# Last stage, first batch: down weights converted by ScalarE and multiplied by GpSimd instead of VectorE

## The edit

VectorE's last decode operation, fp16 codes times 2^14 times scales, is replaced by two: ScalarE writes the codes times 2^14 as fp32 into a new tile `wide`, and GpSimd multiplies `wide` by the scales into Wd. ScalarE does it for tile J - 2 in iteration J, after its two evictions of the gate unit; GpSimd does it for tile J - 2 in iteration J, after its sum of the gate unit. VectorE's next decoding now waits for ScalarE's conversion.

```diff
--- before.py
+++ after.py
@@ -1755,6 +1755,7 @@
         hT = sb("hT", [P, HT, S])
         sq = sb("sq", [P, D])
         td = [sb(f"td{i}", [P, D], I32) for i in range(2)]
+        wide = sb("wide", [P, D])
         ss = sb("ss", [P, NT])
         eps = sb("eps", [P, 1])
         warm = sb("warm", [P, 1])
@@ -1774,6 +1775,7 @@
             sem(n) for n in ("grp", "ev_a", "ev_v", "summed", "silu_done", "h_done", "down", "wd_done"))
         squared, eps_done, root2, inverted, added, last_rows = (sem(n) for n in (
             "squared", "eps_done", "root2", "inverted", "added", "last_rows"))
+        wd_bits, wd_wide = (sem(n) for n in ("wd_bits", "wd_wide"))
 
         def turned_in(J):
 
@@ -1817,6 +1819,9 @@
                     if J >= 1:
                         pool.wait_ge(h_done if w else silu_done, J)
                     nc.gpsimd.tensor_tensor(both[:, w, :], first[:, w, :], third[:, w, :], ALU.add).then_inc(summed, 1)
+                    if w == 0 and LAG <= J < LAG + JT:
+                        pool.wait_ge(wd_wide, J - LAG + 1)
+                        nc.gpsimd.tensor_tensor(Wd[:, J - LAG, :], wide[:], s_d[:, J - LAG, :], ALU.mult).then_inc(wd_done, 1)
 
             @block.tensor
             def _(pe):
@@ -1915,6 +1920,13 @@
                 def root(b, ts):
                     act.wait_ge(squared, NT * b + ts.stop)
                     nc.scalar.activation(ss[:, ts], ss[:, ts], ACT.Sqrt, bias=eps[:], scale=1.0 / D).then_inc(root2, 1)
+
+                def widen(j):
+                    half = td[0][:].bitcast(F16).rearrange("p (o w) -> p o w", w=2)[:, :, 0]
+                    act.wait_ge(wd_bits, j + 1)
+                    if j >= 1:
+                        act.wait_ge(wd_done, j)
+                    nc.scalar.activation(wide[:], half, ACT.Copy, scale=2.0 ** 14).then_inc(wd_wide, 1)
 
                 act.dma_start(s_gu16[:], ins["gate_up_scalesT"].rearrange("(j p) g -> p j g", p=P)).then_inc(scales_in, 16)
                 for t in range(NT):
@@ -1937,6 +1949,8 @@
                             if g == 0 and U >= 2:
                                 act.wait_ge(summed, U - 1)
                             nc.scalar.activation(dst[:, w, :], psQ[:, g, :], ACT.Copy, scale=s_gu[:, row, g:g + 1]).then_inc(ev_a, 1)
+                        if w == 0 and LAG <= J < LAG + JT:
+                            widen(J - LAG)
                         if w == 1 and turned_in(J):
                             high_part(*turned_in(J), 0)
                         if b >= 1 and u == 2 * LAG:
@@ -2010,16 +2024,13 @@
                 def down_codes(j):
                     w = Wd[:, j, :].bitcast(I32)
                     if j >= 1:
-                        dve.wait_ge(wd_done, j)
+                        dve.wait_ge(wd_wide, j)
                     chain.link(nc.vector.tensor_scalar(td[0][:], w, shift[:, 1:2], shift[:, 2:3], ALU.logical_shift_left, ALU.logical_shift_right))
                     chain.mark(nc.vector.tensor_scalar(td[1][:], td[0][:], 1 << 12, 3, ALU.bitwise_and, ALU.logical_shift_left))
 
                 def down_weights(j):
                     chain.wait()
-                    chain.link(nc.vector.scalar_tensor_tensor(out=td[0][:], in0=td[0][:], scalar=7 << 9, in1=td[1][:], op0=ALU.bitwise_and, op1=ALU.bitwise_or))
-                    half = td[0][:].bitcast(F16).rearrange("p (o w) -> p o w", w=2)[:, :, 0]
-                    nc.vector.scalar_tensor_tensor(out=Wd[:, j, :], in0=half, scalar=2.0 ** 14, in1=s_d[:, j, :],
-                                                   op0=ALU.mult, op1=ALU.mult).then_inc(wd_done, 1)
+                    nc.vector.scalar_tensor_tensor(out=td[0][:], in0=td[0][:], scalar=7 << 9, in1=td[1][:], op0=ALU.bitwise_and, op1=ALU.bitwise_or).then_inc(wd_bits, 1)
 
                 def add_projection(t):
                     dve.wait_ge(biased, t + 1)
```

## What the kernel has to compute

```python
def _dequant_fp4(packed_i32, scales_f16, group_size):      # 128
    out_f, in_p = packed_i32.shape
    w = packed_i32.astype(jnp.uint32)
    shifts = jnp.arange(8, dtype=jnp.uint32) * 4
    nib = w[:, :, None] >> shifts & jnp.uint32(15)
    vals = _FP4_LUT[nib.astype(jnp.int32)].reshape(out_f, in_p * 8)
    s_full = jnp.repeat(scales_f16.astype(jnp.float32).T, group_size, axis=1)
    return vals * s_full
...
w_gu = _dequant_fp4(gate_up_packed, gate_up_scales, GROUP_SIZE)   # (2816, 512)
w_down = _dequant_fp4(down_packed, down_scales, GROUP_SIZE)       # (512, 1408)
gate, up = split(einsum('bsh,oh->bso', x, w_gu))                  # 1408 each
h = silu(gate) * up
y = einsum('bsi,hi->bsh', h, w_down)
return y / sqrt(mean(y * y, axis=-1, keepdims=True) + 1e-6)       # added to x
```

## Baseline

| of the profiled execution | before |
|---|---|
| its own time / its span | 1687.02 us / 1685.2 us |
| TensorE matmul busy | 1476.6 us (88%) |
| VectorE busy | 1364.7 us (81%) |
| ScalarE busy | 931.3 us (55%) |
| GpSimd busy | 660.0 us (39%) |
| decode operations on VectorE, first and last start | 1350.3 and 1433.4 us |

### Profiler output for the unedited kernel

How to read it: one execution, slowest core, us unless ns; L and a number is a source line. 1 busy time by engine, 2 the same in 40 slices (tenths; PEclk the granted TensorE clock), 3 DMA queues, 4 the chain that set the end, 5 groups by cost and what they waited for, 6 DMA issues and landing times. The chain is left out here.

```text
span 1685.2 us, 20370 instructions
## 1 busy us (share of the span) xinstructions
PE 1476.6 (88%) x6524; PEld 612.2 (36%) x6524; DVE 1364.7 (81%) x2010; ACT 931.3 (55%) x1237; POOL 660.0 (39%) x442
## 2 busy tenths in 40 slices
PE   5898998997664887889989998999899888999998
PEld 1332433432223432433344334333433333343433
DVE  6999989989998975899877976897689499666654
ACT  3756566575336100557665765576467544556554
POOL 2999999999981613200010010000000133344333
PEclk8899998998897899879999999999999999999999
DMA  7455555455549983410001000100100400000000
GB/s 254 115 148 150 137 154 147 137 155 154 152 98 244 239 171 112 169 48 1 1 1 47 2 1 8 28 1 1 35 1 2 104 1 1 25 1 25 1 25 26
DMA packets 65256, 131.50 MB, mean 78 GB/s; under 512 B 11377, under 2 KB 11377, under 8 KB 64385
## 3 DMA queue, kind: packets, MB, share of 16 engines
q1 hardware_dynamic: 53104, 104.07, 21.6%
q0 software_dynamic: 7168, 25.17, 6.5%
q10 hardware_dynamic: 4880, 0.95, 0.3%
HBM read 134.11 MB, written 12.85 MB: 87 GB/s over the span
## 5 line engine op out<-in xcount | busy, mean ns | idle before, releaser
L1628 DVE TENSOR_REDUCE att_mx<-att_ring 128x1 f32<-128x512 f32 x512 | 322.2, 683 | 40.7 <-PE att_ring L1236 35.2
L372 POOL TENSOR_TENSOR ssm_dBu<-ssm_du,ssm_BC 128x1024 f32<-128x1024 f32 x128 | 304.6, 2386 | 17.4 <-DVE ssm_du L408 17.4
L1453 ACT ACTIVATE att_Pr<-att_psT 128x1024 f32<-128x1024 f32 x256 | 249.0, 1023 | 87.1 <-PE att_psT L1262 83.9
L267 PE MATMUL ssm_psY<-ssm_hC,ident 128*128 128x512 f32 x512 | 255.3, 629 | 35.9 <-POOL ssm_hC L379 18.4
L336 ACT ACTIVATE ssm_dA<-ssm_delta,ssm_negA 128x512 f32<-128x512 f32 x256 | 165.3, 682 | 165.4 <-DVE ssm_hC L428 164.0
L1819 POOL TENSOR_TENSOR mlp_both<-mlp_first,mlp_third 128x512 f32<-128x512 f32 x88 | 126.6, 1439 | 219.6 <-ACT mlp_first L1939 102.3
L2053 DVE SCALAR_TENSOR_TENSOR mlp_first<-mlp_psQ,mlp_s_gu,mlp_first 128x512 f32<-128x512 f32 x176 | 131.6, 748 | 98.5 <-ACT mlp_first L1939 88.3
L473 DVE TENSOR_TENSOR_SCAN ssm_dA<-ssm_dA,ssm_dBu 128x512 f32<-128x512 f32 x148 | 178.3, 1217 | 17.1 <-ACT ssm_dA L336 13.7
L1236 PE MATMUL att_ring<-att_KT,att_QT 64*128 64x512 f16 x512 | 167.2, 390 | 12.6 <-DVE att_mx L1628 5.1
L267 PEld LDWEIGHTS ssm_psY<-ssm_hC,ident 128*128 128x128 f32 x512 | 96.1, 198 | 186.2 <-issue 91.1
L1872 PE MATMUL mlp_psD<-mlp_Wd,mlp_hT 128*128 128x512 f32 x352 | 160.2, 599 | 2.9 <-DVE X L2000 2.9
(11 more groups left out here) (286 smaller groups left out, 2291.6 us busy)
## 6 DMA issues: line engine op xcount, KB each, us to landing
ssm_BC<-bc_rows SPq DMA_DIRECT2D x128, 512.0 KB, 4.8
moe_W<-in_masksT POOLq DMA_DIRECT2D x32, 512.0 KB, 9.1
late_words<-in_gate_upT SPq DMA_DIRECT2D x32, 176.0 KB, 3.9
X<-in_x SPq DMA_DIRECT2D x4, 1024.0 KB, 10.9
rows<-moe_XP SPq DMA_DIRECT2D x4, 1024.0 KB, 16.0
out_x<-X SPq DMA_DIRECT2D x3, 1024.0 KB, 4.3
mlp_Wd<-in_downT SPq DMA_DIRECT2D x8, 352.0 KB, 9.7
ssm_ctxP<-in_ctxT SPq DMA_DIRECT2D x4, 512.0 KB, 12.3
```

The source lines that it names most:

```text
L267: nc.tensor.matmul(psY[:, w, :], ident[:], hC[:, w, g % RC, :], start=False, stop=(n == DS - 1)).then_inc(summed, 1)
L372: nc.gpsimd.tensor_tensor(dBu[:, g % RB], du[:, b % 2, hh * W:(hh + 1) * W, :], BC[:, g % RING, 0, :].unsqueeze(1).broadcast_to([P, W, S]) ...
L1453: nc.scalar.activation(Pr[:, i % NP_], psT[:, i % 2], ACT.Exp).then_inc(exp_done, 1)
L1628: nc.vector.tensor_reduce(mx[:, m % 3, qt, row_order(j)], bank(("score", i)), AX.X, ALU.max).then_inc(maxed, 1)
```

## Timing with the edit

The edit cost 1.0% of the run time.

The changed kernel takes 1705.47 us (median of four runs, 1704.5 to 1706.69) against 1687.72 us before (four runs, 1684.6 to 1692.52). The ratio is 1.0103, with a 95% interval of 1.0078 to 1.0128: 17.8 us slower. The profiled execution took 1704.5 us, its span is 1702.7 us.

A forecast was written before the change was run, and what follows sets the result against it. A closed loop across the engines, 9.52 us per iteration, was taken to bound the first batch: 104.7 us against 90.3, +14.4, plus about 2 us at the batch boundary, sum +16.4, 1703.7 us; predicted 1704 us, range 1695 to 1712.

The forecast's parts named there:

- TensorE's wait: First batch, last stage: TensorE's down product waits for GpSimd's multiply of the same iteration, idle over 2 us each time.
- a loop of 9.52 us per iteration: Iterations 2 to 12: first matmul, evictions, GpSimd's sum and multiply, down product and hand-offs follow one another, together 9.52 us.
- Slowed VectorE operations or late evictions of ScalarE: Rival tested after measuring: GpSimd's multiplies slow VectorE, or ScalarE's conversion delays its evictions, whatever TensorE waits for; no chance given.
- +14.4 us for the loop in 11 iterations: Iterations 2 to 12: 11 x 9.52 = 104.7 us against 90.3 before, so 14.4 us slower.
- the first batch's old pace: Kernel before, first batch of the last stage: VectorE sets the pace, 8.42 us per tile, taken for nine iterations.
- that batch's pace: Kernel before, second batch: decodes nothing, bound by TensorE, 7.27 us per tile, taken for two iterations.
- the multiply: GpSimd's scaling of the down weights inside the loop, estimated at about 1.46 us, the same size as its sum.
- the evictions and hand-offs: Within the loop: ScalarE's first eviction 0.69 us, two VectorE evictions 1.50 us, hand-offs about 0.35 us.
- The batch boundary: Between the batches VectorE waits for a conversion ScalarE makes only in the next batch's first iteration: about 2 us more.
- Nearly all that could be won, about 10 us: First batch: taking the 0.98 us operation off VectorE is nearly all decoding costs it, about 10 us in the batch.
- the strongest way to the other side: Multiply usually done before the down product, first batch near the second's pace, about 1678 us; faster by over 0.5%: 0.04.

## Looking back

### Why the prediction was right, and where its terms were off

**TensorE's wait is the main cause, as forecast.** The change puts the last step of decoding behind GpSimd's sum of the gate unit, in the same iteration in which TensorE needs the weights. The prediction called this a loop of 9.52 us per iteration; it is 9.7 us, from one down product to the next, and six terms of the trace, from the down product through evictions, sum and multiply to the next one, fill it without a gap. With all work left in place and TensorE's wait alone taken away (its down products reading other, finished weights), the kernel took 1685.4 us instead of 1705.5. With GpSimd's multiply put ahead of its sum, nothing else changed, it took 1688.2 us, the time of before. Slowed VectorE operations or late evictions of ScalarE can't be the cause, since both were there in full in the first of these runs.

**The size of the loop.** The forecast had +14.4 us for the loop in 11 iterations: nine at 1.10 us over the first batch's old pace, and the last two, in the second batch, at 2.25 us over that batch's pace. Counted between the down products of tiles 0 and 8, at full clock in both traces, the change adds 11.6 us in eight iterations: 77.4 us (79.10 less 1.69 for one slow down product) against 65.9 (66.50 less 0.65 for the slow first one), 1.45 us each where the forecast had 1.10. "Less" takes out what the lower clock added to these down products. The forecast had the multiply too long (1.46 for 1.33), the evictions and hand-offs too short, and the old pace too slow (8.42 us for 8.23).

**The batch boundary was over-counted.** The forecast added 2 us because VectorE has to wait for a conversion (of tile 9, the tenth) that ScalarE makes only in the next batch; with the loop's 2.25 us that made 4.25 us for this interval. VectorE did wait 4.3 us there, yet the interval across the boundary grew by 1.9 us at full clock (14.17 less 1.70 against 10.55), little more than the loop adds in any iteration. The old kernel held TensorE up at the same place, 2.9 us for the last tile's decoding on VectorE, and this was not set against it: the forecast took the old interval at the second batch's 7.27 us, and it was 10.55. First the row of the kernel before, then that of the changed one:

```profile
1434.84 0.39 PE L1859 MATMUL mlp_psQ<-mlp_xh,late_Vgu 128*128 128x512 f16 x1 [2.90 <-DVE mlp_first L2053]
...
1445.49 0.55 DVE L2028 TENSOR_SCALAR mlp_td<-mlp_Wd,late_shift 128x512 int32<-128x512 int32 x1 [4.34 <-ACT mlp_wide L1929]
```

**A term was missing: TensorE's clock.** Three down products of the changed kernel take 5.33 to 5.37 us instead of 3.67, with single matmuls of 1.19 us instead of 0.59, TensorE's lower level of 1.2 GHz for 2.4 (the granted clock reads 0.50 from 1398 to 1400 us); they cost 5.0 us. The kernel before has two milder ones, 2.0 us. Only down products are counted; in both kernels some matmuls of the units ran at the lower level too, at 0.63 us instead of 0.38. What TensorE did before the first of the three: it had stood idle 2.3 to 2.5 us of every 9.7. The Trainium skill, "TensorE: Matmul & The Clock Gate", section "What's actually happening", says that the throttled state is the default and that activity releases it; the traces agree, as a kernel that makes the wait 1.3 us longer has nine slow down products among the first ten. The misses partly cancel, and that is luck: over the first twelve down products (94.1 us before, 112.9 after, the first one 1.0 us earlier) the change adds 14.8 us at full clock, 1.6 less than the forecast's 14.4 and 2.0, and 3.0 us of clock that the forecast did not have. Together that is the 17.8 us measured, against 16.4 forecast.

**"Nearly all that could be won, about 10 us" was wrong.** The prediction took the operation removed from VectorE, 0.98 us per tile, as what the relief could bring were it not for the loop. With the wait gone it brought 3.1 us in all (1685.4 us against 1688.4 of the kernel before on the same chip). One cause is that GpSimd's multiply slows VectorE's remaining integer shifts: with it they take 1.24 and 0.93 us, with the multiply left out as well 0.925 and 0.427, exactly as before the change, and the kernel takes 1681.2 us, 6.0 below the one before. Decoding cost VectorE 3.37 us per tile with four operations, 3.27 us with three, and 2.54 us with three and no multiply. Even then the gain is 6.0 us and not 10; what holds back the rest was not tried. The 0.98 us were also not all VectorE's own work: the removed operation took 0.69 us by itself and 1.64 us where it started behind GpSimd's sum. So the strongest way to the other side, some 1678 us, was not open to this change even without the loop.

### What to carry to other kernels

When work moves to another engine, ask first when its result is ready compared with when it is needed: a step that lands behind work of the same iteration closes a loop, and its length sets the pace, however idle the engines are, as soon as it is longer than what the busiest engine needs. Put the step an operation earlier in the queue before judging the move; here this one line is worth 17 us. And what an engine is relieved of has to be counted after its neighbour has taken the work: check whether its remaining operations get slower beside it.

### What the runs showed of the hardware

VectorE's integer shifts from SBUF to SBUF are held up when they start while a GpSimd operation is running. From the timeline of the run without TensorE's wait:

```profile
1381.14 1.34 POOL L1825 TENSOR_TENSOR mlp_aside<-mlp_wide,mlp_s_d 128x512 f32<-128x512 f32 x1
...
1381.50 1.26 DVE L2028 TENSOR_SCALAR mlp_td<-mlp_td 128x512 int32<-128x512 int32 x1
```

The shift takes 0.43 us alone. Here it ends at 1382.76, 0.28 us after the multiply. GpSimd's sum does the same, and so already in the kernel before, where the first of the two shifts took 1.49 us behind a sum and 0.55 us with GpSimd idle:

```profile
1425.10 1.59 POOL L1819 TENSOR_TENSOR mlp_both<-mlp_first,mlp_third 128x512 f32<-128x512 f32 x1 [2.92 <-ACT mlp_first L1939]
...
1425.49 1.49 DVE L2014 TENSOR_SCALAR mlp_td<-mlp_Wd,late_shift 128x512 int32<-128x512 int32 x1
...
1431.66 0.55 DVE L2014 TENSOR_SCALAR mlp_td<-mlp_Wd,late_shift 128x512 int32<-128x512 int32 x1
```

An operation of VectorE that started 0.2 us or more ahead of GpSimd's kept its time: in the changed kernel the product at 1393.81 took 0.68 us, with the sum starting at 1394.03. A lead of 0.03 us did not help: the shift at 1386.04 took 1.45 us, with a multiply starting at 1386.07. VectorE's evictions, which read one operand from PSUM, keep 0.75 us in every kernel, and its statistics over one SBUF tile keep 0.68 us inside a sum (at 1367.04 in the kernel before). With the multiply put ahead of the sum, the product of two SBUF tiles is caught as well: 1.54 us instead of 0.68 when the multiply started 0.17 us earlier.

```profile
1389.65 1.16 POOL L1819 TENSOR_TENSOR mlp_Wd<-mlp_wide,mlp_s_d 128x512 f32<-128x512 f32 x1 [0.58 <-ACT mlp_wide L1929]
1389.82 1.54 DVE L2022 TENSOR_TENSOR mlp_hT<-mlp_sg,mlp_both 128x512 f32<-128x512 f32 x1
```

By the Trainium skill, "SBUF — State Buffer", section "Who interferes with whom", VectorE in its two-port modes, or with two inputs in SBUF, shares a pair of ports with a GpSimd instruction that reads SBUF, and whoever issues first has it for the whole instruction. The rows agree: the shift's 1.26 us and the product's 1.54 us lie behind a GpSimd operation that had started first.

The clock did not fall at each wait of the same length: the down products at 1377.85 (idle 2.50 us before) and 1397.05 (2.49 us) differ by 1.7 us. What decides between them was not tried.
